# A four-branch gated normalization over 64 images: SyncE's loop turn, the first step of the upper units, the order of stores and loads, and one ScalarE copy moved

**Profiler page.** One profiled execution on the slowest core, in us unless ns is written; L12 is line 12 of the kernel. 1 busy time (PEld: TensorE's weight loads), 2 busy tenths in 40 slices (PEclk: granted clock), 3 DMA queues, 4 the chain that ended last, 5 costly groups with the idle time before them and its releaser, 6 DMA issues.

```text
span 3421.3 us, 46702 instructions
## 1 busy us (share of the span) xinstructions
PE 2751.1 (80%) x12388; PEld 1758.5 (51%) x12388; DVE 3050.4 (89%) x2850; ACT 2438.8 (71%) x6285; POOL 1484.0 (43%) x1297
## 2 busy tenths in 40 slices
PE   6788998999999899999999899447666666665665
PEld 4566765676676676676676575233332222322232
DVE  6999999999999899899899899239999888887888
ACT  4677777677676686776786777127887788776777
POOL 2698666676676586676676676300000000000000
PEclk8889999999999999999999999778888888888788
DMA  3256676766675675776775774688999999999998
GB/s 129 96 198 206 196 237 200 210 219 215 200 235 185 208 235 167 233 241 178 230 223 186 219 239 147 153 250 351 424 411 412 405 391 392 394 392 387 373 383 361
DMA packets 231872, 899.24 MB, mean 263 GB/s; under 512 B 80281, under 2 KB 141885, under 8 KB 176117
## 3 DMA queue, kind: packets, MB, share of 16 engines
q1 hardware_dynamic: 229109, 890.97, 74.4%
q0 software_dynamic: 1712, 2.79, 0.5%
q10 hardware_dynamic: 768, 2.41, 0.2%
HBM read 575.64 MB, written 320.43 MB: 262 GB/s over the span
## 4 chain that ended last, share of the span: by engine, by line
POOL 30%; issue 23%; DMA 18%; ACT 8%; DVE 7%; PE 3%; SPq 3%; POOLq 1%; ACTq 0%; DVEq 0%
POOL S L746 10%; DMA S<-z_d 9%; DMA out<-S 6%; POOL S L759 6%; POOL S L755 5%; ACT S L946 3%; POOL S L752 3%; POOL S L774 3%; POOL S L769 2%; ACT S L971 2%; ACT S L921 2%; PE PS L1359 2%; DVE S L1199 2%; SPq L476 2%; DVE S L1123 1%
## 5 line engine op out<-in xcount | busy, mean ns | idle before, releaser
L1359 PE MATMUL PS<-S 112*128 112x448 bf16 (+1 forms) x2688 | 698.4, 419 | 386.9 <-DVE S L1199 380.3
L1253 PE MATMUL PS<-S 120*128 120x392 f32 (+3 forms) x2304 | 746.4, 476 | 77.1 <-DMA S<-p_d 77.0
L1278 PE MATMUL PS<-S 128*128 128x224 f32 x3584 | 750.6, 370 | 68.6 <-DMA S<-x 52.0
L1278 PEld LDWEIGHTS PS<-S 128*128 128x128 f32 x3584 | 707.4, 200 | 90.5 <-issue 52.7
L746 POOL TENSOR_TENSOR S<-S 128x2240 f32<-128x2240 f32 x96 | 476.2, 4960 | 499.8 <-DVE S L1086 498.0
L1359 PEld LDWEIGHTS PS<-S 112*128 112x128 bf16 (+1 forms) x2688 | 280.1, 112 | 752.5 <-DVE S L1199 438.3
L1253 PEld LDWEIGHTS PS<-S 120*128 120x128 f32 x2304 | 434.2, 194 | 304.8 <-issue 300.6
L851 ACT ACTIVATE S<-S 128x56 bf16<-128x56 f32 x2048 | 487.2, 246 | 5.8 <-issue 5.8
L1204 DVE SCALAR_TENSOR_TENSOR S<-S 128x3136 f32<-128x3136 f32 x128 | 446.0, 3485 | 44.3 <-ACT S L946 40.1
L1199 DVE TENSOR_TENSOR S<-PS,S 128x1344 f32<-128x1344 f32 (+1 forms) x384 | 455.2, 1239 | 15.4 <-PE PS L1359 15.4
L1095 DVE TENSOR_REDUCE S<-S 128x28 f32<-128x1568 f32 x256 | 442.4, 1768 | 0.0
(11 more groups left out here) (116 smaller groups left out, 2874.1 us busy)
## 6 DMA issues: line engine op xcount, KB each, us to landing
S<-x SPq DMA_DIRECT2D x256, 1568.0 KB, 11.3
out<-S SPq DMA_DIRECT2D x128, 1568.0 KB, 17.1
S<-p_d SPq DMA_DIRECT2D x768, 122.5 KB
p_d<-S SPq DMA_DIRECT2D x16, 3360.0 KB, 10.6
z_d<-S SPq DMA_DIRECT2D x128, 196.0 KB, 9.4
S<-z_d SPq DMA_DIRECT2D x16, 1568.0 KB, 22.3
S<-p_d SPq DMA_DIRECT2D x174, 140.0 KB
p_d<-S SPq DMA_DIRECT2D x16, 1344.0 KB, 14.1
```

The source lines that it names most:

```text
L1253: last = nc.tensor.matmul(dst, band_[:, tap, :], src, start=(number == 0), stop=(number == TAPS - 1), skip_group_check=True)
L1278: ins = nc.tensor.matmul(PS[:, HSUM, 0:HB], IDN, V[:, i % SLOTS, ch * HB:(ch + 1) * HB], start=(ch == 0), stop=(ch == HW // HB - 1))
L1359: ins = nc.tensor.matmul(dst, GT[0:k, j % 2, s, :], SELR[0:k, j % ROWS, cols], start=(s == 0), stop=(s == 2))
```

**Starting point.**

| | us |
|---|---|
| median of 3 runs | 3434.16 |
| lowest, highest | 3425.02, 3444.11 |
| the profiled execution, its time | 3423.12 |
| its span | 3421.3 |
| busy: DVE, PE, ACT, POOL | 3050.4, 2751.1, 2438.8, 1484.0 |
| 826 to 1100 us (about one batch of stage one): DVE, PE, ACT, POOL busy in 274.0 | 261.93, 257.85, 202.43, 189.90 |

**Task.**

```python
# x: (64, 256, 56, 56) f32, as 8 batches of T = 8 frames
def _branch(x5, w, g, b, axis):
    y = jnp.moveaxis(x5, axis, 1)
    p = jnp.stack([y.max(axis=1), y.mean(axis=1)], axis=1)     # pooled over one axis
    z = conv3d(p, w, 3x3x3, padding 1)                         # 2 channels -> 1
    mu = z.mean(); var = ((z - mu) ** 2).mean()
    z = (z - mu) * lax.rsqrt(var + EPS) * g + b
    return x5 * jnp.moveaxis(jax.nn.sigmoid(z), 1, axis)
v = group_norm(x, 32 groups)
x + 0.25 * (branch(v, over C) + branch(v, over T) + branch(v, over H) + branch(v, over W))
```

**Patch.**

`SECOND` goes from 3 to 4, so the lower eight units are spread over seven steps instead of six, and the upper fourteen over nine instead of ten. In SyncE's step the stores of units stand ahead of the loads of the next units. The store `s1_store` moves from behind step 2 to step 6 (`p1_store`, at `SECOND + 1`, to step 5). SyncE's loop body is cut at another place: a turn ends behind the load of tile 15, issued at step 14. On ScalarE the copy that starts the running maximum over T (128x3136, once per half batch) moves from the end of the step to behind the first two rows.

```diff
-FIRST, SECOND = -3, 3
+FIRST, SECOND = -3, 4
...
-            def step1(b, i, first, last):
+            def tile_in(b, i, first, last):
...
                     sp.dma_start(V[:, slot, :], xt[b, k // T, k % T]).then_inc(x_in[slot], 16)
+
+            def behind_tile(b, i, first, last):
...
-                if i + 1 != SECOND:
-                    units_in(b, i + 1)
...
                 for e, q, kind, u in placed(b, i - 1) if i else placed(b - 1, STEPS - 1):
                     unit_store(e, q, kind, u)
+                if i + 1 != SECOND:
+                    units_in(b, i + 1)
                 if i == SECOND + 1 and not first:
                     p1_store(b - 1, sp, p1_out)
+                if i == SECOND + 2 and not first:
+                    s1_store(b - 1, sp, s1_out)
                 if i + 1 == SECOND and not first and not last:
-                    s1_store(b - 1, sp, s1_out)
                     sp.wait_ge(pads_out, PADS)
                     sp.wait_ge(p2_out[1], b * 16)
                     sp.wait_ge(p34_out[1], b * 16)
...
-            for i in range(STEPS):
-                step1(0, i, True, False)
+            turn = STEPS - 2
+            for i in range(turn + 1):
+                tile_in(0, i, True, False)
+                if i < turn:
+                    behind_tile(0, i, True, False)
             with sp.Fori(1, B) as b:
-                for i in range(STEPS):
-                    step1(b, i, False, False)
+                for i in range(turn, STEPS):
+                    if i > turn:
+                        tile_in(b - 1, i, False, False)
+                    behind_tile(b - 1, i, False, False)
+                for i in range(turn + 1):
+                    tile_in(b, i, False, False)
+                    if i < turn:
+                        behind_tile(b, i, False, False)
+            for i in range(turn, STEPS):
+                if i > turn:
+                    tile_in(B - 1, i, False, False)
+                behind_tile(B - 1, i, False, False)
             for i in range(SECOND):
-                step1(B, i, False, True)
+                tile_in(B, i, False, True)
+                behind_tile(B, i, False, True)
             end()
...
                 rows(0, 2)
                 for e, q, kind, u in late(b, i):
                     unit(e, q, kind, u)
+                if tile_here and t2 == 0:
+                    if not (first and j2 == 0):
+                        act.wait_ge(t_maxed, m2)
+                    nc.scalar.copy(TACC[:, 0], V[:, j2 % SLOTS, :]).then_inc(t_maxed, 1)
                 rows(2, 5)
...
-                if tile_here and t2 == 0:
-                    if not (first and j2 == 0):
-                        act.wait_ge(t_maxed, m2)
-                    nc.scalar.copy(TACC[:, 0], V[:, j2 % SLOTS, :]).then_inc(t_maxed, 1)
                 for e, q, kind, u in place(b, i, 0):
                     unit(e, q, kind, u)
```

**Predicted.** VectorE was taken to bound the first stage, so only its idle time could be won. Sum: 3434 - 42 (stall) - 8 (copy) - 2 (SyncE's turn) + 5 (end) = 3387 us, between 3366 and 3422 us.

**Outcome.** Change in run time: +1.7%.

| | before | changed |
|---|---|---|
| median, us | 3431.05 (4 runs) | 3487.46 (4 runs) |
| lowest, highest | 3425.02, 3444.11 | 3482.14, 3491.52 |
| ratio to before, 95% interval | | 1.0167, 1.0146 to 1.0188 |
| the profiled execution, its span | 3423.12, 3421.3 | 3482.14, 3480.3 |

The account below looks back on a forecast made before the run.

Parts of the forecast that it names:

- the later start of the upper units: First stage: upper units come a step later, when pooled planes have landed and the s1 store is out of the way.
- The pace: First stage: VectorE sets the pace, busy 261.93 of 274.0 us in the middle stretch, so only its idle time can be won.
- the unit's store goes ahead of the load: SyncE's queue: an evicted unit's store no longer waits behind the next unit load; second cut of the chain, within the 42 us.
- density: Fourteen upper units in nine steps, s1 store at step 6: ScalarE waits for stores or TensorE for a tile; slower, 0.07.
- the old stall: VectorE's wait for the late normalized tile at the first upper units: about 7 us in each of seven batches, 48 estimated.
- The stall at the first upper units: VectorE waiting for L892 in the first stage: 48 of 63.9 us estimated as this stall, 42 expected back.
- The copy in mid-step: ScalarE's copy fills time spent waiting for TensorE's statistics and frees VectorE's L1077: 8 of the 9.7 us gained.
- The end: One lower unit is loaded later, in front of the serial chain of the last units: 5 us added.
- The way to slower that I named: First stage, doubled steps: old stall stays and one more of 7 us comes in seven batches, about 3480 us; slower, 0.07.

**Why the prediction was wrong.**

I forecast 3387 us, between 3366 and 3422, and the changed kernel took 3487 us. (A unit is a piece of the convolutions: SyncE loads it, TensorE multiplies, ScalarE evicts, SyncE stores.) The cause is the order of SyncE's DMAs: the diff put the loads of the next units, and left their stores, behind the stores of the finished planes (3360 and 1344 KB) at steps 2 and 10 of every batch, and so also behind SyncE's wait until these planes are finished. With unit stores and loads both moved ahead of the plane stores and nothing else touched, the kernel took 3393.05 us, 94 us less, and 36 us less than the kernel before. At step 10 the harm needs the later start of the upper units too: it is by this that a unit of six loads falls there.

**The pace.** I said that VectorE sets the pace of the first stage, so that only its idle time counts. That held: over five batches its busy time was 1261.12 us before and 1262.28 us after, and the stretch grew by 41.9 us, all but 1.2 of them idle.

**The step that failed: "the unit's store goes ahead of the load".** I read the moved lines as the order between unit stores and unit loads, and priced only what that frees. The same lines also move the loads from ahead of the plane stores to behind them. I gave this no term. In the changed kernel the six loads at step 10 took 8.81 us to issue behind the plane stores; TensorE waited 6.39 us for them, and VectorE 6.80 us for a transpose that TensorE does after the unit. This stall and one of 1.42 us right after it come in each of seven batches, 56.2 us together, and the kernel lost 56. Moving only the unit stores ahead of the plane stores gave 3465.48 us, so that is worth 22 of the 94 us and moving the loads as well 72; doing both at step 10 alone gave 3419.30 us, so step 10 is worth 68. Counted from the tile load of that step, the last of the six loads was issued 12.4 us later than in the kernel with the loads in front: 7.4 us of it a later start, of which some 4 are SyncE's wait for the planes, and 5.0 a longer issue (8.81 against 3.81 us). The Trainium skill (DMA: Bandwidth & Descriptors, section Two DMAs through the same engine are not ordered) says that within one queue of one DMA engine descriptors start in order. By that rule the loads' data also wait behind the bytes of the plane stores; how much of TensorE's wait is this, no run here shows.

**The later start of the upper units** I counted as part of the gain, and as a danger only through density. It also moved a unit of six loads from step 10 to step 11, and so its loads to step 10, where the planes are stored. With the upper units back at step 3 and the new order kept, VectorE waited 4.8 us for that transpose in the whole run instead of 46.8. That kernel still took 3470.12 us, as the old stall stayed, 54.8 us together, and TensorE waited 85.5 us for tiles, 35.7 more than in the changed kernel.

**The stall at the first upper units.** I expected 42 us back from one stall of about 7 us in each of seven batches. Nothing came back: with the smaller ones beside it, it was 54.9 us before and 55.1 in the changed kernel, now in three parts, such as 3.94, 2.04 and 1.86 us. The part with ScalarE went as I said, since its waits for unit stores fell from 66.0 to 29.6 us. The part with TensorE did not, since the loads of a lower unit now stand behind the plane stores of step 2, and TensorE waited 6.36 us for them where it had waited 8.36 for the first upper unit. With the plane stores out of the way 31.5 us are left, so even then the term is 23 us and not 42. That the store had to go ahead of the load was right: with the loads put in front of stores and plane stores alike, ScalarE waited 179.6 us for unit stores and the kernel took 3520.84 us.

**The copy in mid-step.** I counted 8 us gained. Alone in the kernel before it cost 12 us (3441.03 us, ratio 1.0035, interval 1.0011 to 1.0059): the 9.7 us wait of the running maximum went, and VectorE's wait for the normalized tile grew from 78.8 to 100.8 us. So the size and the sign of this term were wrong.

**The end.** I added 5 us. VectorE starts its first instruction behind the loop at 2249.60 us, after a wait of 90.15, before, and at 2303.98, after a wait of 85.95, in the changed kernel. From the start of that wait to the end of the span it is 1261.9 us before and 1262.3 us after, so the end moved by 0.4 us.

**The way to slower that I named** was that the old stall stays and one more of 7 us comes in each batch, about 3480 us. That picture is what the trace shows, and the number was close, but the mechanism that I gave for it is not the one measured. I gave density: fourteen upper units in nine steps make ScalarE wait for stores or TensorE for a tile. ScalarE's waits for unit stores fell to 29.6 us and TensorE's waits for tiles in the first stage stayed at 50 us (52.0 before, 49.8 after); what TensorE waited for was unit data behind the plane stores, and 3393.05 us was reached with the same fourteen units in nine steps.

Three things stay open. SyncE's loop turn behind a tile load was not tried alone. The upper units from step 3 with stores and loads ahead of the plane stores were not tried either, so what density costs in the best order is not known. And the 36 us by which the reordered kernel beats the one before are not split among the turn, the later units, the stores ahead of the loads and the copy; of these only the copy was measured by itself, as a loss. In the profiled executions of the two, VectorE's waits in front of its first two instructions on a tile fell from 88.5 us (78.8 and 9.7) to 65.1 us, which is most of the 24.6 us between their spans.

**What to carry to other kernels.**

When a diff reorders lines of an engine that only issues DMAs, write down the full order of all DMAs in the step before and after, large ones with their sizes, and ask of each small load what now stands in front of it, the waits of the issuing engine among it: here plane stores in front of the unit stores and loads cost 94 us, 72 of them through the loads. Do the same for what another part of the change puts at that step, as here a unit of six loads. Then follow what waits for that load in the consumer's own program order, since all behind it waits too. The order that was fastest here: stores that free a buffer, then small loads that someone needs next, then large stores that nobody waits for soon.

**What the runs showed of the hardware.**

The issue of a DMA has no fixed price. The same six loads of 140 KB held SyncE for 3.81 us ahead of the plane stores and for 8.81 us behind them. What makes the issue longer was not measured apart: the DMA engines were busy in both stretches (shares of 0.96 and 0.99).

Here a wait for data cost TensorE more than the wait. After 6.39 us without work the granted clock was 0.69 over 24 matmuls, which took 6.86 us; with a granted clock of 1.00 the same 24 took 4.87 us.

Moving a 2.8 us ScalarE copy into a place where the engine had been seen to wait was no gain: the kernel got 12 us slower, although ScalarE had waited 2.08 us in front of its copy of the statistics at the step that I read. The copy is longer than that wait, so part of it may be passed on to the tile's normalization. How much of the 12 us is this was not measured apart.
